# Reordering the projections of a graph layer on TensorE: language quarters between the mixes, two turned chunks, kept copies in halves

## The chip, the cores and the metric

The kernel runs on one core of one Trainium2 chip. The metric is device microseconds of one execution; before the change the median of 3 runs is 516.37 us (514.84 to 516.96).

## The reference

The input x holds 128 graphs of 64 nodes with 512 features. Two layers, each followed by a layer norm over the features:

```python
x = _layernorm(x + einsum('bnf,nm->bmf', x, adj*adj) + bias)
z_l, z_g, v = h @ W_lang.T, h @ W_grav.T, h @ W_V.T        # h = x
A_l = maximum(zn @ zn.T, 0) * not_eye                      # zn: rows of z_l over their norm
A_g = exp(-d2 / (2 sigma^2)) * not_eye                     # d2: squared distances of rows of z_g
K = w_l * row_normalised(A_l * adj) + (1 - w_l) * row_normalised(A_g * adj)
x = _layernorm(x + (K @ v) @ W_O.T)
```

The kernel never forms z_l and z_g. It uses the symmetric matrices L = W.T W of each side, of which it keeps the lower blocks (diagonal blocks halved in part) and symmetrises the small 64 x 64 products later, and it folds W_V and W_O into one matrix M.

## The kernel before, in words

The 128 graphs are worked in 16 groups of 8 graphs; a group is four tiles ("pairs") of 128 rows by 512 features. Each float32 operand is split into a high and a low float16 part, and each product is three float16 matmuls (high x high, low x high, high x low). One pass of the loop, called an iteration here, works on several groups at once: TensorE computes the first layer ("mix") of the next group, the projections, values and Gram matrices of the current group g, and the attention of the group before. Five engines run written-out queues of instructions, each in its own order, and meet through semaphores. The order in each queue is set by hand: functions `iteration` of TensorE (L705), ScalarE (L947), VectorE (L1340) and GpSimd (L1615), and the loop of SyncE (L422), which issues all DMAs.

TensorE, before, in one iteration: mix 0 (L478, two of the four pairs of the next group, 64 x 64 tiles, four at a time); language projections j = 0, 1, 2 (L527; 9, 6 and 3 full 128 x 128 matmuls for the off-diagonal blocks); language quarters (L539; 36 matmuls of 64 x 64 tiles for the diagonal blocks, in three sets of 12, four at a time); mix 1 (the other two pairs); gravity projections 4, 5, 6; the transposes of the kernel matrix K of the group before (`kernel_t`, L648); gravity quarters; attention (L677); value product 0 (L575), Gram products (L597), value products 1 to 3; spread (L641), which overlaps mix 0 of the next iteration.

Eight PSUM banks are shared. Products j = 0 to 7 stand in `unit_bank` (L209), the values in `value_bank` (L210). A bank can be written again only when ScalarE has copied its high part (`p_high` L837, `u_high` L842) and VectorE has written its low part (`p_low` L1125, `u_low` L1115). So project(4) writes a bank that nobody holds, project(5) waits for the first p_low, project(6) for the second, and its last matmul for the third.

Where quarters need the two halves of a diagonal block side by side, SyncE copies parts of the transposed rows to the other 64 partitions (`turn`, L390: four DMAs of 128 or 192 KB for three of four chunks). Also on SyncE's queue, in order, are eight transposes (L372), the copy of the normalised rows y to h for the second residual (`keep_rows`, L375, 1 MB), the turns, the store of the output and the load of x. VectorE's `add_bias` (L1071) overwrites y, so its first use in a group waits for the kept copy (`h_kept`).

VectorE, before, from the top of an iteration: add_bias 0 and 1, row_stats 0 and 1 (L1097), row_moments, then the small steps of the attention rows (`gravities` to `row_factors`), norm_rows 0 and 1 (L1110), scale_rows, sum_sides (L1209, which feeds kernel_t), p_low 0, 1, 2, add_bias 2, p_low 3, add_bias 3 and so on; it closes with similarities (L1170) and u_low 3.

Of the kernel before, what the change touches and what calls it, by code (L numbers as in the profile page):

```python
# [23 lines left out]
F16 = mybir.dt.float16  # L24
# [5 lines left out]
P = 128  # L30
# [28 lines left out]
def resnorm_graph_kernel(nc, x, adj, bias, w_lang, w_grav, w_v, w_o, gate, log_sigma, out):  # L59
# [20 lines left out]
    with ctx:  # L80
# [18 lines left out]
        ht_hi = [sb(f"ht_hi{i}", [P, DC, ROWS], F16) for i in range(2)]  # L99
        ht_lo = [sb(f"ht_lo{i}", [P, DC, ROWS], F16) for i in range(2)]  # L100
        ht_turn = sb("ht_turn", [P, 2, DC - 1, ROWS], F16)
# [51 lines left out]
        l_hi = {s: sb(f"l_{s}_hi", [P, NBLK, P], F16) for s in ("lang", "grav")}  # L153
        l_lo = {s: sb(f"l_{s}_lo", [P, NBLK, P], F16) for s in ("lang", "grav")}
        l_turn = sb("l_turn", [P, 2, 2, DC - 1, P], F16)
# [52 lines left out]
        last_ku_bank = [*front, ps_k, proj[0]]  # L208
        unit_bank = [*proj, ps_t, ps_k, *proj]  # L209
        value_bank = [ps_k, *proj]  # L210
        opening_value_bank = [ps_v, *proj]
# [54 lines left out]
        h_kept = sem("h_kept")  # L266
# [5 lines left out]
        proj_done = sem("proj_done")  # L272
        phi_ready = sem("phi_ready")
# [72 lines left out]
        def _(sp):  # L346
# [17 lines left out]
            def transposes(g):  # L364

                for n, p in enumerate(MIXED):
                    if n == 2 and g is groups[1]:
                        keep_rows(g)
# [6 lines left out]
            def keep_rows(g):  # L375

                sp.wait_ge(h_ready, g.count(4, 4))
                if g is not groups[1]:
                    sp.wait_ge(sum_ready, g.prev().prev().count(4, 4))
                sp.dma_start(h[g.parity][:, :, :], y[:, :, :]).then_inc(h_kept, 16)  # L380

            def turn_weights():

                for side, s in enumerate(("lang", "grav")):
                    for part, (l, ready) in enumerate(((l_hi, wt_hi), (l_lo, wt_lo))):
                        sp.wait_ge(ready, 1 + side)
                        sp.dma_start(l_turn[L, side, part, 0:2, :], l[s][GR, 0:3:2, :]).then_inc(l_turned[side], 16)
                        sp.dma_start(l_turn[GR, side, part, :, :], l[s][L, 1:4, :]).then_inc(l_turned[side], 16)

            def turn(g):  # L390
# [64 lines left out]
        def _(pe):  # L455
# [36 lines left out]
            def project(g, j, first, mixed=None, before=None):  # L492

                c, s = j % 4, ("lang", "grav")[j // 4]
                if j == 0:
                    pe.wait_ge(ht_hi_loaded[g.parity], g.half * 64 + 64)
                    pe.wait_ge(ht_lo_loaded[g.parity], g.half * 64 + 64)
                if first:
                    if j in (0, 4):
# [3 lines left out]
                    if j == 4:  # L503
                        pe.wait_ge(norm_copied, 2)
                elif j < 3:
                    pe.wait_ge(ulo_ready, g.prev().count(4, j + 2))
                if j > 4:
                    pe.wait_ge(plo_ready, g.count(8, j - 4))
                passes = [(k, a, b) for k in range(c + 1, DC)
                          for a, b in ((l_hi, ht_hi), (l_hi, ht_lo), (l_lo, ht_hi))]  # L510
                for n, (k, a, b) in enumerate(passes):
                    if n == len(passes) - 1 and j == 2:
                        pe.wait_ge(ht_turned, g.count(64, 64))
                        if first:
                            pe.wait_ge(l_turned[0], 64)
# [1183 lines left out]
```

## Time and profile before

| | before |
|---|---|
| median of 3 runs | 516.37 us |
| the profiled execution | 517.51 us |
| its span, first to last instruction | 515.7 us |
| mean granted TensorE clock | 0.996 |
| busy: TensorE, VectorE, ScalarE, GpSimd | 502.5, 425.8, 408.2, 256.5 us |
| share of the chain that ended last: TensorE | 84% |

The execution counts what lies around the span too (1.8 us). Busy time of TensorE is modelled at matmul ends, and matmuls overlap, so one matmul shows 0.38 us while a new one starts each 0.216 us; in the timeline the distance from start to start is what counts.

### The profile page before, as it was taken

To read this page: it belongs to the slowest core of one execution; us is meant where nothing else is said; L and a number is where in the kernel's file an instruction comes from. 1 tells how busy PE (TensorE), PEld (TensorE's weight loads), DVE (VectorE), ACT (ScalarE), POOL (GpSimd) and SP (SyncE) were. 2 spreads that over 40 slices of the span, in tenths; PEclk is the share of its full clock that TensorE was granted. 3 is DMA by queue.
4 is the path that set the end of the run, shared out by engine and by line. 5 is a ranking of instruction groups with operands and counts; after the bars stand their busy time and mean duration, and the time that the engine had idled before them with its cause. 6 is when DMAs were issued, how large, how long until landed. Compare 5 with 4: busy or idle time off the path is not lost.

```text
span 515.7 us, 15646 instructions
## 1 busy us (share of the span) xinstructions
PE 502.5 (97%) x5858; PEld 268.9 (52%) x5858; DVE 425.8 (83%) x1006; ACT 408.2 (79%) x844; POOL 256.5 (50%) x344
## 2 busy tenths in 40 slices
PE   9999899999999999999999999999999999999993
PEld 7544454645464544646464645546464645545461
DVE  1667879797898989798998989798988989797585
ACT  0668867878989898989889898889889886947536
POOL 1336365655474655555464655654564746435021
PEclk9999999999999999999999999999999999999998
DMA  8996275593766758574756658675757563646304
GB/s 221 307 155 152 65 176 99 154 196 79 244 117 205 145 168 203 167 189 129 204 105 215 136 174 188 173 193 143 200 106 222 117 202 78 168 124 140 117 3 163
DMA packets 99884, 81.77 MB, mean 159 GB/s; under 512 B 72976, under 2 KB 77328, under 8 KB 97936
## 3 DMA queue, kind: packets, MB, share of 16 engines
q1 hardware_dynamic: 99856, 81.39, 62.7%
q8 instruction: 18, 0.29, 0.2%
q14 instruction: 10, 0.08, 0.1%
HBM read 21.27 MB, written 16.78 MB: 74 GB/s over the span
## 4 chain that ended last, share of the span: by engine, by line
PE 84%; DMA 5%; DVE 4%; SPq 3%; ACT 2%; issue 1%; POOL 1%; POOLq 0%; ACTq 0%; DVEq 0%
PE proj L575 23%; PE proj L527 17%; PE ps_t L597 8%; PE ps_k L575 7%; PE proj L539 6%; PE ps_k L527 6%; DMA x_in<-in_x 5%; PE front L478 4%; PE ps_k L539 4%; PE ps_t L539 2%; PE ps_t L677 2%; PE front L677 2%; PE proj L798 1%; PE ps_v L641 1%; DVE p_lo L1125 1%
## 5 line engine op out<-in xcount | busy, mean ns | idle before, releaser
L1535 POOL TENSOR_TENSOR x_lo<-x_in,x_hi 128x512 f16<-128x512 f32 x60 | 71.1, 1188 | 51.5 <-DVE ks_sb L1209 38.2
L1540 POOL TENSOR_TENSOR h_lo<-y,h_hi 128x512 f16<-128x512 f32 x60 | 69.6, 1180 | 48.5 <-ACT h_hi L831 48.5
L575 PE MATMUL proj<-m_hi,ht_hi 128*64 128x512 f16 x384 | 73.9, 379 | 0.0
L575 PE MATMUL proj<-m_hi,ht_lo 128*64 128x512 f16 x384 | 73.8, 379 | 0.0
L575 PE MATMUL proj<-m_lo,ht_hi 128*64 128x512 f16 x384 | 73.8, 379 | 0.0
L539 PE MATMUL proj<-ht_turn,l_turn 64*64 64x512 f16 x432 | 68.1, 379 | 0.0
L837 ACT ACTIVATE p_hi<-proj 128x512 f16<-128x512 f32 x96 | 51.5, 594 | 18.1 <-PE proj L539 18.1
L1125 DVE TENSOR_TENSOR p_lo<-proj,p_hi 128x512 f16<-128x512 f32 x96 | 60.1, 681 | 4.0 <-ACT p_hi L837 3.7
L597 PE MATMUL ps_t<-p_hi,ht_hi 128*64 128x128 f16 x512 | 43.9, 219 | 3.0 <-DVE p_lo L1125 2.8
L890 ACT ACTIVATE o<-o,nmr,rstd 128x512 f32<-128x512 f32 x60 | 43.9, 803 | 2.4 <-POOL nmr L1561 1.7
L597 PE MATMUL ps_t<-p_lo,ht_hi 128*64 128x128 f16 x512 | 43.8, 219 | 0.0
L597 PE MATMUL ps_t<-p_hi,ht_lo 128*64 128x128 f16 x512 | 43.8, 219 | 0.0
L1078 DVE SCALAR_TENSOR_TENSOR y<-front,xinv,bias_b 128x512 f32<-128x512 f32 x60 | 43.2, 741 | 0.6 <-DMA h<-y 0.4
L885 ACT ACTIVATE o_square<-o,omean 128x512 bf16<-128x512 f32 x60 | 42.7, 717 | 0.4
L821 ACT ACTIVATE x_in<-x_in,xscale 128x512 f32<-128x512 f32 x60 | 42.8, 719 | 0.0
L816 ACT ACTIVATE x_square<-x_in 128x512 bf16<-128x512 f32 x60 | 37.3, 632 | 6.9 <-DMA x_in<-in_x 6.9
L1097 DVE BATCH_NORM_STATS2 stats<-y 128x6 f32<-128x512 f32 x64 | 42.1, 679 | 0.0
L831 ACT ACTIVATE h_hi<-y 128x512 f16<-128x512 f32 x60 | 36.1, 634 | 6.7 <-DVE y L1110 6.6
L827 ACT ACTIVATE x_hi<-x_in 128x512 f16<-128x512 f32 x60 | 37.6, 628 | 0.9
L527 PE MATMUL proj<-ht_hi,l_lang_hi 128*128 128x512 f16 x96 | 36.6, 381 | 0.0
L527 PE MATMUL proj<-ht_hi,l_lang_lo 128*128 128x512 f16 x96 | 36.4, 379 | 0.0
L527 PE MATMUL proj<-ht_lo,l_lang_hi 128*128 128x512 f16 x96 | 36.4, 379 | 0.0
(286 smaller groups left out, 1562.7 us busy)
## 6 DMA issues: line engine op xcount, KB each, us to landing
x_in<-in_x SPq DMA_DIRECT2D x32, 512.0 KB, 7.8
h<-y SPq DMA_DIRECT2D x15, 1024.0 KB, 5.1
out<-o SPq DMA_DIRECT2D x15, 1024.0 KB, 5.3
ht_turn<-ht_hi SPq DMA_DIRECT2D x16, 192.0 KB, 5.0
ht_turn<-ht_lo SPq DMA_DIRECT2D x16, 192.0 KB, 3.3
ht_turn<-ht_hi SPq DMA_DIRECT2D x16, 128.0 KB, 5.0
ht_turn<-ht_lo SPq DMA_DIRECT2D x16, 128.0 KB, 4.1
w_raw_lang<-in_L_gnn_W_lang SPq DMA_DIRECT2D x4, 256.0 KB, 3.5
```

The source lines that it names most:

```text
L527: pe.matmul(unit_bank[j][:, :], a[s][:, blk(k, c), :], b[g.parity][:, k, :], start=(n == 0), stop=False, skip_group_check=True)
L539: return pe.matmul(unit_bank[4 * side + c][cols, :], w, x, start=start, stop=True, skip_group_check=True)
L575: mm = pe.matmul(at[q * N:(q + 1) * N, :], a[g.parity][:, k, rows:rows + N], b[:, k, :], start=(n == 0), stop=(n == len(passes) - 1))
L597: mm = pe.matmul(ps_t[q * N:(q + 1) * N, p * P:(p + 1) * P], t[g.parity][:, c, b * N:(b + 1) * N], a[:, c, b, :, :].rearrange("p s n -> p ...
L821: act.activation(x_in[g.parity][:, p, :], x_in[g.parity][:, p, :], ACT.Copy, scale=xscale[g.parity][:, 0:1]).then_inc(xscaled_ready, 1)
L837: act.activation(p_hi[:, j % 4, :, j // 4, :], by_batch(unit_bank[j]), ACT.Copy).then_inc(phi_ready, 1)
L885: act.activation(o_square[:, p, :], o[:, p, :], ACT.Square, scale=D ** -0.5, bias=omean[:, p:p + 1], accum_out=ovar[:, p:p + 1]).then_inc( ...
L890: act.activation(o[:, p, :], o[:, p, :], ACT.Identity, scale=rstd2[:, p:p + 1], bias=nmr2[:, p:p + 1]).then_inc(out_ready, 1)
L1078: dve.scalar_tensor_tensor(out=y[:, MIXED[p], :], in0=front[p % 2][:, :], scalar=xinv[g.parity][:, 0:1], in1=bias_b[:, :], op0=ALU.mult, o ...
L1125: dve.tensor_tensor(p_lo[:, j % 4, :, j // 4, :], by_batch(unit_bank[j]), p_hi[:, j % 4, :, j // 4, :], ALU.subtract).then_inc(plo_ready, 1)
L1535: pool.tensor_tensor(x_lo[:, p, :], x_in[g.parity][:, p, :], x_hi[:, p, :], ALU.subtract).then_inc(xlo_ready, 1)
L1540: pool.tensor_tensor(h_lo[:, MIXED[n], :], rows[:, MIXED[n], :], h_hi[:, MIXED[n], :], ALU.subtract).then_inc(hlo_ready, 1)
```

## The change

TensorE's order in an iteration becomes: mix 0, language quarters, mix 1, language projections 0, 1, 2, gravity projections 6, 4, 5, kernel_t, gravity quarters, attention, and the rest as it was. The first iteration keeps its quarters behind the projections, with gravity projections 6, 4, 5. Because quarters now open a bank, the start and stop flags, the counts of `proj_done` and the waits move: the quarters wait for the transposes, u_low 2 and t_copy of the group before, and from their second set on for the turned chunks; project(4) waits for the first p_low and project(5) for the second; project(6) for u_low 3. Each set of quarters carries a wait of TensorE on its own earlier matmuls (`quarters_done`). Quarters are distributed so that only chunk 0 and chunk 1 are turned: two DMAs of 128 KB. The kept copy goes behind the turns, in two halves of 512 KB with a semaphore each. VectorE, ScalarE and GpSimd are reordered as the diff shows. Core of the diff:

```diff
-        unit_bank = [*proj, ps_t, ps_k, *proj]
-        value_bank = [ps_k, *proj]
+        unit_bank = [*proj, ps_t, *proj[0:2], ps_k, proj[2]]
+        value_bank = [*proj, ps_k]
...
-            def keep_rows(g):
-                sp.wait_ge(h_ready, g.count(4, 4))
-                if g is not groups[1]:
+            def keep_rows(g, half):
+                pairs = slice(half, PAIRS, 2)
+                sp.wait_ge(h_ready, g.count(4, 2 * half + 2))
+                if half == 0 and g is not groups[1]:
                     sp.wait_ge(sum_ready, g.prev().prev().count(4, 4))
-                sp.dma_start(h[g.parity][:, :, :], y[:, :, :]).then_inc(h_kept, 16)
+                sp.dma_start(h[g.parity][:, pairs, :], y[:, pairs, :]).then_inc(h_kept[half], 16)
...
-                for part, (part_t, loaded) in enumerate(((ht_hi, ht_hi_loaded), (ht_lo, ht_lo_loaded))):
-                    sp.wait_ge(loaded[g.parity], g.half * 64 + 64)
-                    sp.dma_start(ht_turn[L, part, 0:2, :], part_t[g.parity][GR, 0:3:2, :]).then_inc(ht_turned, 16)
-                    sp.dma_start(ht_turn[GR, part, :, :], part_t[g.parity][L, 1:4, :]).then_inc(ht_turned, 16)
+                sp.wait_ge(ht_hi_loaded[g.parity], g.half * 64 + 64)
+                sp.wait_ge(ht_lo_loaded[g.parity], g.half * 64 + 64)
+                sp.dma_start(ht_turn[L, :, :], ht[g.parity][GR, :, 1, :]).then_inc(ht_turned, 16)
+                sp.dma_start(ht_turn[GR, :, :], ht[g.parity][L, :, 0, :]).then_inc(ht_turned, 16)
...
                 transposes(groups[n + 1])
+                turn(groups[n + 1])
                 if n > 0:
-                    keep_rows(groups[n + 1])
-                turn(groups[n + 1])
+                    keep_rows(groups[n + 1], 0)
+                keep_rows(groups[n + 1], 1)
...
-                elif j < 3:
-                    pe.wait_ge(ulo_ready, g.prev().count(4, j + 2))
-                if j > 4:
-                    pe.wait_ge(plo_ready, g.count(8, j - 4))
+                elif j == 6:
+                    pe.wait_ge(ulo_ready, g.prev().count(4, 4))
+                if j in (4, 5):
+                    pe.wait_ge(plo_ready, g.count(8, j - 3))
...
+                if not first:
+                    diagonal_blocks(g, 0, opens=True)
+                    if has_next:
+                        mix_waits(nxt, 1)
+                        pe.sem_inc(mix_clear, 1)
+                        mix(nxt, 1)
                 project(g, 0, first)
...
                 project(g, 2, first, mixed=nxt)
-                diagonal_blocks(g, 0)
                 if first:
+                    diagonal_blocks(g, 0)
...
+                project(g, 6, first)
                 project(g, 4, first)
-                project(g, 5, first)
-                project(g, 6, first, before=before)
+                project(g, 5, first, before=before)
...
+            def opening_waits(g):
+                pe.wait_ge(ht_hi_loaded[g.parity], g.half * 64 + 64)
+                pe.wait_ge(ht_lo_loaded[g.parity], g.half * 64 + 64)
+                pe.wait_ge(ulo_ready, g.prev().count(4, 3))
+                pe.wait_ge(t_ready, g.prev().count(1, 1))
+                pe.sem_inc(banks_clear, 1)
```

ScalarE and VectorE (`iteration`) and GpSimd:

```diff
-                p_high(g, 4, False)
-                if has_square:
-                    x_squares(third, 0)
-                p_high(g, 5, False)
-                p_high(g, 6, False)
-                p_high(g, 7, False)
+                for j in range(4, 8):
+                    p_high(g, j, False)
                 if has_next:
                     if has_square:
+                        x_squares(third, 0)
...
                     h_high(nxt, 3)
+                    if has_split:
+                        x_high(split, 3)
                     t_copy(g, False)
...
                     add_bias(nxt, 1)
+                    u_low(before, 3)
                     row_stats(nxt, 0)
...
                 row_factors(before)
                 if has_next:
+                    add_bias(nxt, 2)
+                p_low(g, 0)
+                if has_next:
                     norm_rows(nxt, 0)
                     norm_rows(nxt, 1)
                 scale_rows(before)
                 sum_sides(before)
-                p_low(g, 0)
                 p_low(g, 1)
                 p_low(g, 2)
-                if has_next:
-                    add_bias(nxt, 2)
                 p_low(g, 3)
...
                     similarities(g)
-                    u_low(g, 3)
...
-                ln2(before)
                 if has_split:
                     x_low(split, 3)
+                ln2(before)
```

In the first iteration GpSimd's first h_low also waits for VectorE's last m_low (`wt_lo`), and u_low 3 moves to the second iteration.

## Rows read from the trace of the kernel before

**Rows 1.** The page, busy time and share of the span of TensorE.

```profile
PE 502.5 (97%) x5858; PEld 268.9 (52%) x5858; DVE 425.8 (83%) x1006; ACT 408.2 (79%) x844; POOL 256.5 (50%) x344
```

**Rows 2.** Waits of TensorE, the costliest one: total us, times, longest.

```profile
PE ps_t L597 <- DVE p_lo L1125: 2.8, 2, 1.8
```

**Rows 3.** Timeline of TensorE, one steady iteration: start, us, line, operation.

```profile
245.81 0.43 PE L641 MATMUL ps_v<-r_sb,w_spread 64*64 64x256 f32 x2
...
246.08 0.38 PE L641 MATMUL ps_v<-r_sb,w_spread 64*64 64x256 f32 x2
...
246.73 0.38 PE L478 MATMUL front<-x_lo,wmix_hi 64*64 64x512 f16 x2
247.04 0.39 PE L527 MATMUL proj<-ht_hi,l_lang_hi 128*128 128x512 f16 x1
247.27 0.38 PE L527 MATMUL proj<-ht_lo,l_lang_hi 128*128 128x512 f16 x1
...
251.03 0.40 PE L539 MATMUL proj<-ht_hi,l_lang_hi 64*64 64x512 f16 x2
...
253.00 0.39 PE L478 MATMUL front<-x_hi,wmix_hi 64*64 64x512 f16 x4
...
255.70 0.38 PE L527 MATMUL proj<-ht_hi,l_grav_hi 128*128 128x512 f16 x1
...
257.64 0.38 PE L648 MATMUL ps_v<-ident,ks_sb 128*128 128x128 f32 x2
...
274.51 0.43 PE L641 MATMUL ps_v<-r_sb,w_spread 64*64 64x256 f32 x2
```

**Rows 4.** Timeline of VectorE, the same iteration (idle before in brackets).

```profile
246.59 0.42 DVE L1170 SCALAR_TENSOR_TENSOR a_sb<-s_sb,ps_v 128x256 f32<-128x256 f32 x1 [0.78 <-PE ps_v L641]
246.92 0.68 DVE L1115 TENSOR_TENSOR uv<-proj,uv 128x512 f16<-128x512 f32 x1
247.52 1.40 DVE L1078 SCALAR_TENSOR_TENSOR y<-front,xinv,bias_b 128x512 f32<-128x512 f32 x2
248.84 1.28 DVE L1097 BATCH_NORM_STATS2 stats<-y 128x6 f32<-128x512 f32 x2
...
252.32 1.00 DVE L1110 TENSOR_SCALAR y<-y,mv,rstd 128x512 f32<-128x512 f32 x2
...
254.29 1.88 DVE L1125 TENSOR_TENSOR p_lo<-proj,p_hi 128x512 f16<-128x512 f32 x3
```

**Rows 5.** First iteration: VectorE's last low parts and TensorE's Gram matmul behind them.

```profile
59.74 1.85 DVE L1125 TENSOR_TENSOR p_lo<-proj,p_hi 128x512 f16<-128x512 f32 x3
...
61.74 0.25 PE L597 MATMUL ps_t<-p_hi,ht_hi 128*64 128x128 f16 x2 [1.83 <-DVE p_lo L1125]
```

**Rows 6.** Timeline of ScalarE: language p_high 0 and 1; t_copy.

```profile
252.57 1.08 ACT L837 ACTIVATE p_hi<-proj 128x512 f16<-128x512 f32 x2 [0.76 <-PE proj L539]
...
266.82 0.60 ACT L848 ACTIVATE t_sb<-ps_t 128x512 f32<-128x512 f32 x1 [0.85 <-PE ps_t L597]
```

**Rows 7.** Timeline of GpSimd: the start of the second layer norm.

```profile
245.91 0.20 POOL L1556 TENSOR_TENSOR ve<-ovar,eps_ln 128x4 f32<-128x4 f32 x1 [1.51 <-ACT o_square L885]
```

**Rows 8.** Timeline of SyncE's queue: last transpose, kept copy, first turn.

```profile
268.74 1.26 SPq L372 DMA_TRANSPOSE ht_lo<-h_lo  x1
270.10 0.54 SPq L380 DMA_DIRECT2D h<-y  x1
270.74 0.63 SPq L396 DMA_DIRECT2D ht_turn<-ht_hi  x1
```

**Rows 9.** DMA issues by line: count, KB each, median us to landing.

```profile
h<-y SPq DMA_DIRECT2D x15, 1024.0 KB, 5.1
...
ht_lo<-h_lo SPq DMA_TRANSPOSE x64, 2.5
```

**Rows 10.** The turned tile (ht_turn): landing of its 64 DMAs.

```profile
DMA to landing us min/median/max: 2.4/4.2/5.3
```

**Rows 11.** The line of the kept copy (L380): landing of its 15 DMAs.

```profile
DMA to landing us min/median/max: 4.9/5.1/5.7
```

More of the change, by code:

```diff
@@ L265, in resnorm_graph_kernel @@
         hlo_ready = sem("hlo_ready")
-        h_kept = sem("h_kept")
+        h_kept = [sem(f"h{half}_kept") for half in range(2)]
         ht_hi_loaded = [sem(f"ht_hi{i}_loaded") for i in range(2)]
@@ L272, in resnorm_graph_kernel @@
         proj_done = sem("proj_done")
+        quarters_done = sem("quarters_done")
+        quarters_clear = sem("quarters_clear")
+        banks_clear = sem("banks_clear")
+        turned_clear = sem("turned_clear")
         phi_ready = sem("phi_ready")
@@ L511, in project @@
                 for n, (k, a, b) in enumerate(passes):
[L512 to L515, printed above, removed]
-                            pe.wait_ge(m_copied, DC)
-                        else:
-                            pe.wait_ge(t_ready, g.prev().count(1, 1))
-                        if mixed:
-                            mix_waits(mixed, 1)
@@ L525, in project @@
                         if before:
                             pe.wait_ge(ks_ready, before.count(1, 1))
-                    pe.matmul(unit_bank[j][:, :], a[s][:, blk(k, c), :], b[g.parity][:, k, :],
-                              start=(n == 0), stop=False, skip_group_check=True)
-            def diagonal_blocks(g, side, attended=None, nxt=None):
+                    mm = pe.matmul(unit_bank[j][:, :], a[s][:, blk(k, c), :], b[g.parity][:, k, :],
+                                   start=(opens and n == 0), stop=not opens, skip_group_check=True)
@@ L551, in diagonal_blocks @@
-                mm.then_inc(proj_done, 2)
+                    quarter(2, L, L, w, x, start=(opens and n == 0))
+                    quarter(3, GR, GR, w, x, start=(n == 0))
+                    quarter(0, GR, L, w, x, start=(opens and n == 0))
+                    mm = quarter(1, L, GR, w, x, start=(opens and n == 0))
+                mm.then_inc(quarters_done, 1)
+                if opens:
+                    pe.wait_ge(ht_turned, g.count(32, 32))
+                    pe.sem_inc(turned_clear, 1)
@@ new lines, in diagonal_blocks @@
+                for n, (w, x) in enumerate(products):
+                    quarter(1, L, L, w, x, start=(opens and n == 0))
+                    quarter(0, GR, GR, w, x, start=(opens and n == 0))
+                    quarter(0, GR, L, w, x, turned=True)
+                    mm = quarter(1, L, GR, w, x, turned=True)
+                if not opens:
+                    mm.then_inc(proj_done, 2)
+                pe.wait_ge(quarters_done, g.count(2, side + 1))
+                pe.sem_inc(quarters_clear, 1)
@@ L1353, in iteration @@
                     row_moments(nxt, 0)
+                else:
+                    u_low(before, 3)
                 gravities(before)
@@ L1455, in _ @@
                 norm_rows(g0, p, into=h[0])
-            dve.memset(hold[:, :], 0.0).then_inc(h_kept, 16)
+            for half in range(2):
+                dve.memset(hold[:, :], 0.0).then_inc(h_kept[half], 16)
+                dve.wait_ge(h_kept[half], 16)
             for k in range(DC):
```

113 lines of the change are left out of this document (58 added, 55 removed).

## The prediction

> **What bounds the kernel now.** I read the page's busy times first, then TensorE's waits, then the timelines of TensorE, VectorE and SyncE's queue over one steady iteration. TensorE is busy for 97% of the span [rows 1], and its costliest wait adds up to 2.8 us in two places [rows 2]: it waits for almost nothing, so its queue sets the time. One iteration runs from the spread at 245.81 to the next at 274.51, 28.70 us [rows 3], and 14 iterations have both a group before and a next group. The reader should look at starts, not at busy time. Within one tile shape a matmul follows the last by about 0.216 us; where the shape changes, mix at 246.73 to projection at 247.04, it takes 0.31, and the next one 0.23 [rows 3], so a change of shape costs 0.115 us. VectorE is the engine to fear: from add_bias at 247.52 to the third p_low its rows stand end to end [rows 4]. What TensorE needs from it has little room: project(5) starts at 255.70 [rows 3] and needs the first p_low, which starts at 254.29 and takes about 0.68, done at 254.97 [rows 4].
>
> **The change, part by part.**
>
> *Changes of shape.* Mixes and quarters have one shape, the projections of both sides another. Today the shape changes at mix to projection and projection to quarters for each side; behind the change the language side's pair is gone: 2 x 0.115 = 0.23 us in 14 iterations and in the last one, 15 x 0.23 = 3.5 us.
>
> *TensorE's nominal order afterwards*, in the times of the iteration shown: mix 0 has its last start at 246.73, so quarters start at 246.95. They take 1.93 (251.03 to 253.00 less the 0.03 of a slow first start [rows 3]), to 248.88; mix 1 three slots, 0.645, to 249.52; a change of shape, 249.64; 18 language matmuls at 0.2157, 3.88, to 253.52; project(6) with 3, 0.65, to 254.17; project(4) with 9, 1.94, to 256.11, where project(5) starts if nothing is late.
>
> *What VectorE must deliver by then.* project(4) now needs p_low 0 at 254.17, project(5) p_low 1 at 256.11. Before, the first p_low was wanted at 255.70 and the second 1.29 later, at 257.00. So both are wanted earlier by 1.5 and 0.9 us, and VectorE's queue ahead of them changes. Let A be the start of add_bias 0. Mix 0 ends at 246.73 + 0.38 = 247.11; from the spread's end (246.08 + 0.38 = 246.46) to similarities at 246.59 it took VectorE 0.13 [rows 3, 4], so A = 247.24, against 247.52 before. From A, by starts [rows 4]: two add_bias 1.32 (247.52 to 248.84); u_low 3, moved in, 0.60 (246.92 to 247.52); row_stats to row_factors 3.48 (248.84 to 252.32); add_bias 2, moved in, half of 1.32, 0.66; p_low 0, moved up, 0.60 (three in 1.88); norm_rows, scale_rows and sum_sides 1.97 (252.32 to 254.29); p_low 1 with its full 0.68. p_low 0 ends at A + 6.74 and p_low 1 at A + 9.31. From the last of three p_low (59.74 + 1.85 = 61.59) to the matmul that waited for it at 61.74 it takes 0.15 [rows 5]. So project(4) can start at 247.24 + 6.89 = 254.13, just in time, and project(5) at 247.24 + 9.46 = 256.70, which is 0.59 us late. This is the term that decides, and the cover is gone: TensorE has nothing else queued. add_bias 2, in the middle of the chain, waits for mix 1 (249.5) and not the other way.
>
> *The kept copy.* Today it is issued at 270.10, ahead of the turns [rows 8], and lands after 5.1 us, 4.9 to 5.7 [rows 9, 11], by 275.2, well ahead of the next add_bias at 247.52 + 28.70 = 276.22. Afterwards it stands behind the turns, and SyncE waits ahead of these until the last transpose has landed, 268.74 + 2.5 = 271.24 [rows 8, 9]. Two issues of 0.63 with gaps of 0.05 put the first half at 272.65. Landing for 512 KB is not in the trace: the shortest turn, 128 or 192 KB, lands in 2.4 [rows 10], 1 MB in 4.9 [rows 11]; on that line 512 KB takes 3.5. Bounds: 2.4 (275.05) and, if each DMA pays the whole queue, 5.1 (277.75). I take 3.5, 276.15, against an unhindered A of 247.24 + 28.70 = 275.94. x_squares 0 moved behind the four p_high lets h_high 2 and the transposes start up to 0.1 earlier, so the copy delays A by some 0.15 us; bounds 0 and 1.8, the nearest rows speaking for under 0.5. The second half is wanted only by add_bias 2, A + 5.40, and is free. The Trainium skill, "DMA: Bandwidth & Descriptors", section on the anatomy of one DMA, fits 2.0 us plus bytes over 436 GB/s, for a queue of another kind. An estimate from that page is 3.2 us for the half, which would leave A at 275.94 and the sum below at +4.8. For the whole copy it gives 4.4 where the trace has 4.9 to 5.7 [rows 11], so I keep the line through the rows.
>
> *The turns.* Wanted from the second set of quarters on, 246.95 + 0.64 = 247.59, in the next iteration 276.3. The second turn, issued at about 271.98, lands after 2.4 to 5.3 [rows 10], 274.4 to 277.3. If late, TensorE waits in the quarters, but it has 0.75 us to wait at project(5) anyway; only what exceeds that costs. Taken at 0, bounds 0 and 0.3.
>
> *Mix 1* needs add_bias 1, A + 1.40 + 0.15 = 248.79 or, with the late copy, 248.94, against 248.88: at most 0.1, swallowed in the same way.
>
> *Extra waits in TensorE's own queue* (quarters_done, banks_clear, turned_clear): the awaited set's last quarter ends 0.38 after its start and the next use is three slots, 0.64, away. No row shows such a wait alone; 0 to 0.1 us each. Those on the language side come ahead of project(5) and are swallowed; the gravity side's could cost up to 1.5 us in 15 iterations. Taken at 0.
>
> *At nothing:* p_high 0, since project(0) now ends at 251.74 and ScalarE sat idle ahead of it [rows 6], long before VectorE comes to p_low 0; x_high 3 ahead of t_copy (into an idle 0.85 [rows 6]); x_low 3 ahead of ln2 (into an idle 1.51 [rows 7]), its price being a later store of the output if that gap closed; p_low 2, 3 and kt_low, wanted 1 us or more after they are there; x_low 0, which waits for sum_sides 1.4 us later, with the transposes of pairs 0 and 1 behind it, since SyncE then idles before those of the others. The first iteration keeps its order with p_low 0 done 0.5 us ahead; its fewer turns and later h_low lie beside waits for other work.
>
> **The sum.** Per iteration -0.23 + 0.59 + 0.15 = +0.51 us. As a check from the other side: spread to A 1.43, late copy 0.15, A to project(5) 9.46, its 6 matmuls 1.29, and 257.64 to 274.51 unchanged, 16.87: 29.20 against 28.70. The second way shows that the saved shape changes don't count: they lie ahead of a point that VectorE sets. 14 x 0.51 = 7.1; the last iteration has no add_bias in VectorE's queue and keeps its -0.23. Together +6.9 us. The profiled execution took 517.51 us, 1.14 above the median of the runs shown; 517.51 + 6.9 = 524.4, and on the median 516.37 + 6.9 = **523.3 us**. Slower.
>
> **Rivals.**
>
> *The chain is shorter than its rows.* If p_low 1 comes 0.6 us earlier from A (a smaller answer time to mix 0, shorter steps in the new order) and the copy is on time, project(5) never waits and the 3.5 us of shape changes are kept: 512.9 us, faster. The point from which it turns is 0.34 us off the chain of 9.46 with a timely copy: then the iteration stays at 28.70. For it: the trace has no iteration in this order, and a gain of 3.5 us is well founded. Against: VectorE's rows leave no gap [rows 4], and A can't come before mix 0 has ended. A chance of 0.12, and 0.12 more for something between, 514 to 519.
>
> *The copy is late by 0.6 us or more*, since the turns' bytes go ahead of it and it now consists of shorter pieces: each tenth adds 14 x 0.1 = 1.4 us; at 0.6 late, 523.3 + 14 x 0.45 = 529.6. For it: turns in today's order land up to 5.3 after issue [rows 10], behind the copy. Against: 256 KB ahead of it instead of 640 KB behind. Chance 0.12.
>
> *Shape changes cost the same in the new order*, so that nothing is saved. Then the nominal start of project(5) is 256.34, its wait 0.36, and the sum is the same but for 0.2 in the last iteration. It can't be told by the time and has no chance of its own.
>
> **How the numbers follow.** The forecast, VectorE's chain with a copy late by 0 to 0.5, has 0.64: 14 x 0.36 - 0.2 = 4.8 to 14 x 0.86 - 0.2 = 11.8, so 521 to 528 us. The range reaches from 515.0, into the in-between case, to 529.0, short of the late copy's middle; left out are the faster rival and about half of the late one. About 0.5%, 2.6 us, is what a measurement of this kernel can tell from no change. Faster by more than that (below 513.8): 0.13; within it: 0.13; slower (above 518.9): 0.74.
>
> **What would show it.** In the profile afterwards: quarters right behind mix 0 without the 0.31 step; a wait of TensorE at the first matmul of project(5) for p_lo, some 0.5 to 0.6 us in each of 14 iterations, the largest total among its waits; VectorE without a gap from add_bias 0 to p_low 1, 9.3 us; add_bias 0 released now and then by the DMA h<-y. Wrong, if TensorE shows no wait at project(5) and iterations of 28.5 us; or if its main wait stands elsewhere, at mix 1 or the second set of quarters.

## The result, and the profile after

The changed kernel took 527.79 us (median of 3 runs, 525.93 to 528.93) against 516.37 before: slower, ratio 1.0205, 95% interval 1.0162 to 1.0248. The spans of the two profiled executions are 526.0 and 515.7 us, 10.3 apart. That distance is split below. One later profiled execution, that of e2_ulow3, took 746.19 us at a granted clock of 0.655, against 0.986 or more in all others, and is left out of that kernel's time.

The page of the changed kernel, busy time of each engine:

```profile
PE 504.7 (96%) x5858; PEld 273.4 (52%) x5858; DVE 437.3 (83%) x1007; ACT 409.2 (78%) x844; POOL 256.4 (49%) x344
```

TensorE has 2.2 us more busy time than in [rows 1], in a span 10.3 longer: it stands still more often. Its waits (what waited, what it waited for, total us, times, longest) say where; the line that was at the top in [rows 2] is down to one wait, in the first iteration.

```profile
PE proj L530 <- DVE p_lo L1150: 6.8, 13, 1.3
PE front L484 <- DVE y L1103: 1.9, 2, 1.5
PE front L484 <- issue: 1.3, 1, 1.3
PE ps_t L620 <- DVE p_lo L1150: 1.1, 1, 1.1
...
PE proj L552 <- DMA ht_turn<-ht: 0.3, 1, 0.3
```

The costliest is a projection for p_lo, 13 times, 0.46 us in most and 1.3 at the longest. To see which projection, the timeline of TensorE in a steady iteration, with the spread that opens the next one, and at the end one matmul of iteration 13 (iterations are counted from 0 here).

```profile
248.59 0.43 PE L664 MATMUL ps_v<-r_sb,w_spread 64*64 64x256 f32 x2
...
249.50 0.38 PE L484 MATMUL front<-x_lo,wmix_hi 64*64 64x512 f16 x2
249.68 0.41 PE L552 MATMUL proj<-ht,l_lang_f 64*64 64x512 f16 x3
...
251.80 0.41 PE L484 MATMUL front<-x_hi,wmix_hi 64*64 64x512 f16 x4
...
257.31 2.12 PE L530 MATMUL proj<-ht,l_grav_f 128*128 128x512 f16 x9
259.88 1.47 PE L530 MATMUL proj<-ht,l_grav_f 128*128 128x512 f16 x6 [0.46 <-DVE p_lo L1150]
...
278.05 0.43 PE L664 MATMUL ps_v<-r_sb,w_spread 64*64 64x256 f32 x2
...
467.78 1.47 PE L530 MATMUL proj<-ht,l_grav_f 128*128 128x512 f16 x6 [1.29 <-DVE p_lo L1150]
```

The 6 matmuls at 259.88 are project(5). The bracket counts from the modelled end of the matmul before; by starts, project(4)'s 9 begin at 257.31 and would give way at 257.31 + 9 x 0.216 = 259.25, so project(5) is 0.63 late. The quarters at 249.68 follow mix 0's last start by 0.18, without the step of 0.31 that [rows 3] had there: the change of shape is gone. The iteration lasts 278.05 - 248.59 = 29.46 us, against 28.70 in [rows 3].

VectorE's timeline from the spread of the same iteration, then three rows from other iterations: add_bias of the next one, add_bias of iteration 12, kernel_scale of iteration 13.

```profile
247.23 1.61 DVE L1177 TENSOR_TENSOR s_sb<-s_sb,t_sb 128x512 f32<-128x512 f32 x1
...
250.25 1.41 DVE L1103 SCALAR_TENSOR_TENSOR y<-front,xinv,bias_b 128x512 f32<-128x512 f32 x2 [0.42 <-PE front L484]
...
255.57 0.17 DVE L1226 TENSOR_TENSOR cfac<-dinv,rk 128x8 f32<-128x8 f32 x1
255.90 0.75 DVE L1103 SCALAR_TENSOR_TENSOR y<-front,xinv,bias_b 128x512 f32<-128x512 f32 x1 [0.16 <-issue]
256.57 0.68 DVE L1150 TENSOR_TENSOR p_lo<-proj,p_hi 128x512 f16<-128x512 f32 x1
...
259.14 1.28 DVE L1150 TENSOR_TENSOR p_lo<-proj,p_hi 128x512 f16<-128x512 f32 x2
...
279.62 1.41 DVE L1103 SCALAR_TENSOR_TENSOR y<-front,xinv,bias_b 128x512 f32<-128x512 f32 x2 [0.33 <-DMA h<-y]
...
427.93 1.41 DVE L1103 SCALAR_TENSOR_TENSOR y<-front,xinv,bias_b 128x512 f32<-128x512 f32 x2 [1.80 <-DMA h<-y]
...
465.86 1.26 DVE L1234 TENSOR_TENSOR ks_sb<-c_sb 128x256 f32<-128x256 f32 x1
```

From add_bias 0 at 250.25 VectorE works with hardly a gap until p_low 1 at 259.14, 8.89 us; p_low 1 ends at about 259.82 and project(5) starts 0.06 later. This is the prediction's chain, and it does set the end. project(4) waits a little too, though no bracket shows it: it would start at 256.47 + 3 x 0.216 = 257.12, and starts 0.19 later, 0.06 after p_low 0 has ended (256.57 + 0.68). Ahead of it add_bias 0 is released by mix 0 or by the kept copy. SyncE's queue: the second turn and the two halves of the copy for iteration 1, for the row at 279.62 and for the one at 427.93; then add_bias 0 of iteration 1 on VectorE, and the landings of all 30 halves:

```profile
98.19 1.35 SPq L402 DMA_DIRECT2D ht_turn<-ht  x1
99.65 1.28 SPq L385 DMA_DIRECT2D h<-y  x2
...
275.62 0.62 SPq L402 DMA_DIRECT2D ht_turn<-ht  x1
276.34 1.28 SPq L385 DMA_DIRECT2D h<-y  x2
...
422.89 1.28 SPq L385 DMA_DIRECT2D h<-y  x2
```

```profile
102.87 1.41 DVE L1103 SCALAR_TENSOR_TENSOR y<-front,xinv,bias_b 128x512 f32<-128x512 f32 x2 [2.01 <-DMA h<-y]
```

```profile
DMA to landing us min/median/max: 3.1/3.8/5.6
```

The first half is issued at 276.34 and frees VectorE at 279.62, 3.28 later; in iteration 12 it takes 427.93 - 422.89 = 5.04. In iteration 1 it takes no longer than usual, 102.87 - 99.65 = 3.22, but it is issued 0.02 after the spread at 99.63, where the one at 276.34 goes 1.71 ahead of its spread.

**Where the 10.3 us lie.** Taking the starts of the spreads from the two timelines:

| stretch | before | after | difference |
|---|---|---|---|
| to the first spread | 72.34 | 70.42 | -1.92 |
| iterations 0, 3 to 11 (10) | 28.70 each | 29.21 to 29.47, mean 29.36 | +6.6 |
| iterations 1, 2, 12, 13 | 29.99, 28.69, 28.67, 28.66 | 30.98, 29.91, 30.69, 30.34 | +5.9 |
| last | 22.77 | 22.46 | -0.31 |

12.5 in the 14 iterations, less 1.92 and 0.31, is the distance of the spans. (Iteration 1 was long before the change too: there the Gram waited 0.95 for p_low.)

### The profile page after: what moved, and what is told of

The parts are those of the page before. It is cut to its first block, busy times and chain, and to the rows that moved or that the text cites. A ratio compares the mean times of both kernels' runs of the same rounds, so it can differ in the third digit from the quotient of the medians.

```text
span 526.0 us, 15732 instructions
## 1 busy us (share of the span) xinstructions
PE 504.7 (96%) x5858; PEld 273.4 (52%) x5858; DVE 437.3 (83%) x1007; ACT 409.2 (78%) x844; POOL 256.4 (49%) x344
## 4 chain that ended last, share of the span: by engine, by line
PE 48%; DVE 24%; DMA 10%; issue 7%; SPq 4%; ACT 3%; POOL 2%; DVEq 1%; POOLq 0%; ACTq 0%
PE proj L598 17%; PE proj L530 7%; PE ps_t L620 7%; DMA h<-y 6%; DVE p_lo L1150 4%; PE proj L552 4%; DVE stats L1122 3%; DVE y L1135 2%; PE ps_k L552 2%; DVE uv L1140 2%; PE proj L826 2%; DMA o<-in_L_gnn_W_O 2%; DVE deg L1208 2%; DMA ht<-h_lo 2%; PE ps_t L700 2%
## 5 line engine op out<-in xcount | busy, mean ns | idle before, releaser
L598 PE MATMUL proj<-m_hi,ht 128*64 128x512 f16 x752 | 118.4, 380 | 0.0
L598 PE MATMUL proj<-m_lo,ht 128*64 128x512 f16 x376 | 72.2, 379 | 0.0
L530 PE MATMUL proj<-ht,l_lang_f 128*128 128x512 f16 x288 | 65.1, 380 | 0.0
L598 PEld LDWEIGHTS proj<-m_hi,ht 128*64 128x64 f16 x752 | 43.1, 110 | 40.8 <-issue 6.1
L530 PE MATMUL proj<-ht,l_grav_f 128*128 128x512 f16 x240 | 57.0, 380 | 6.9 <-DVE p_lo L1150 6.8
L620 PEld LDWEIGHTS ps_t<-p_hi,ht 128*64 128x64 f16 x1024 | 43.4, 110 | 5.4 <-issue 3.0
L620 PE MATMUL ps_t<-p_hi,ht 128*64 128x128 f16 x1024 | 44.7, 219 | 1.3 <-DVE p_lo L1150 1.1
L530 PEld LDWEIGHTS proj<-ht,l_lang_f 128*128 128x128 f16 x288 | 26.9, 98 | 36.6 <-issue 6.6
L620 PE MATMUL ps_t<-p_lo,ht 128*64 128x128 f16 x512 | 43.8, 219 | 0.0
L598 PE MATMUL ps_k<-m_hi,ht 128*64 128x512 f16 x256 | 41.2, 380 | 0.0
## 6 DMA issues: line engine op xcount, KB each, us to landing
o<-in_L_gnn_W_O SPq DMA_DIRECT2D x1, 1024.0 KB, 10.3
```

What stands on the lines that cost most here:

```text
L530: mm = pe.matmul(unit_bank[j][:, :], a[s][:, blk(k, c), :], b[g.parity][:, k, :], start=(opens and n == 0), stop=not opens, skip_group_che ...
L598: mm = pe.matmul(at[q * N:(q + 1) * N, :], a[g.parity][:, k, rows:rows + N], b[:, k, :], start=(n == 0), stop=(n == len(passes) - 1))
L620: mm = pe.matmul(ps_t[q * N:(q + 1) * N, p * P:(p + 1) * P], t[g.parity][:, c, b * N:(b + 1) * N], a[:, c, b, :, :].rearrange("p s n -> p ...
```

## The experiments

The theory to be tested: VectorE's chain from add_bias 0 to p_low 1 gates project(5) and sets the iteration (theory 1 where the expectations count). Rivals: the kept copy, which releases the chain late; the new waits and the turns in TensorE's own queue; GpSimd's x_low 3, now beside VectorE's sum of similarities. All ratios are to the kernel before; all edits but the one of e6_turns are to the changed kernel. What "comes back" is the difference of two ratios, times 516.4 us; each ratio has an interval of 0.2 to 0.6% to either side, so a difference of 1 to 3 us is only as sure as the steps seen in the traces beside it.

### Shortening the chain: e1_plow1, e4_bias2, e2_ulow3

e1_plow1 brings p_low 1 forward, past norm_rows, scale_rows and sum_sides:

```diff
                 p_low(g, 0)
+                p_low(g, 1)
...
                 sum_sides(before)
-                p_low(g, 1)
                 p_low(g, 2)
```

> Theory 1 (VectorE's queue from add_bias 0 to p_low 1 sets the start of project(5)): with p_low 1 right behind p_low 0 it is ready some 7.6 us after add_bias 0 instead of 9.6; the wait at project(5), 0.46 us and more, goes, a wait of about 0.2 to 0.4 at project(4) stays, and some 0.5 to 0.6 us come back in each of 14 iterations: 7 to 8 us less than the changed kernel, about 520 us. Theory 2 (the late kept copy sets most of the loss): project(5) isn't what counts, under 3 us come back. Theory 3 (the added waits of TensorE on itself cost the time): no change, 527 to 528 us.

522.92 us, ratio 1.0115 (1.0058 to 1.0173). TensorE's waits:

```profile
PE front L484 <- DVE y L1103: 1.7, 2, 1.2
...
PE proj L530 <- DVE p_lo L1150: 0.8, 1, 0.8
```

The wait at project(5) is gone from all iterations but 13, and steady iterations come to 28.8 and 29.0 us. So p_low 1 was the gate: 0.90% of 516.4, 4.6 us, come back. That is less than the 7 to 8 expected, since two waits lie just beneath: project(4) for p_low 0 (still 0.19 late in an even iteration, by its start), and mix 1 for add_bias 1 in iterations with a late copy.

e4_bias2 takes add_bias 2 out of the chain again, ahead of both p_low:

```diff
-                if has_next:
-                    add_bias(nxt, 2)
                 p_low(g, 0)
...
                 p_low(g, 2)
+                if has_next:
+                    add_bias(nxt, 2)
```

> add_bias 2 back behind p_low 2. Theory 1: the chain to p_low 0 and p_low 1 is shorter by 0.66 us for the step and some 0.2 for the waits ahead of it; the wait at project(4) goes and that at project(5) shrinks to under 0.2: 0.7 to 0.85 us in each of 14 iterations, 10 to 12 us less than the changed kernel, about 517 us. Theory 2: under 3 us. Theory 3: no change.

517.93 us, ratio 1.0025 (0.9997 to 1.0053): 9.3 us back, a little under the 10 to 12 expected, and no wait for p_lo at a projection is left. VectorE's timeline shows why it is worth more than its 0.66:

```profile
251.19 0.17 DVE L1226 TENSOR_TENSOR cfac<-dinv,rk 128x8 f32<-128x8 f32 x1
251.29 0.69 DVE L1150 TENSOR_TENSOR p_lo<-proj,p_hi 128x512 f16<-128x512 f32 x1
...
253.87 1.28 DVE L1150 TENSOR_TENSOR p_lo<-proj,p_hi 128x512 f16<-128x512 f32 x2
```

p_low 0 starts 0.10 after row_factors' last step, where add_bias 2 started 0.33 after it; with add_bias 0 at 245.87 in this iteration p_low 1 starts 8.00 after it, where it was 8.89. Steady iterations come to 28.6 and 28.7. The 0.23 of the shape changes go for the most part to mix 1, which waits for add_bias 1 and starts 3.23 us after the spread in this iteration instead of the nominal 3.07. The late copies remain, in iterations 1, 2 and 12 (29.67, 29.15, 29.92).

e2_ulow3 puts u_low 3 back behind similarities, out of the chain:

```diff
-                    u_low(before, 3)
...
                     similarities(g)
+                    u_low(g, 3)
```

> u_low 3 back to the end of VectorE's queue. Theory 1: the chain from add_bias 0 to p_low 1 is 0.6 us shorter and add_bias 0 starts up to 0.15 later; about 0.45 to 0.5 us come back in each of 14 iterations, 6 to 7 us, about 521 us. Theory 2: add_bias 0 waits for the copy anyway, so u_low 3 ahead of it fills the wait, and the same 0.4 to 0.6 come back; this run does not tell the two apart, it prices the step. Theory 3: no change.

520.78 us (median of 10 runs), ratio 1.0085 (1.0054 to 1.0115), 6.2 us back, as expected. Here only the time speaks.

### The kept copy: e3_keep0

The first half goes ahead of the turns again:

```diff
                 transposes(groups[n + 1])
-                turn(groups[n + 1])
                 if n > 0:
                     keep_rows(groups[n + 1], 0)
+                turn(groups[n + 1])
```

> First half of the kept copy ahead of the turns. Theory 1: add_bias 0 no longer waits for it; in the usual iteration it starts at most 0.2 us sooner after the spread, and only the four iterations in which the copy was late by 0.7 to 2.0 us gain more: 3 to 6 us less than the changed kernel, 522 to 525 us, and the wait at project(5) stays. Theory 2: more than 6 us come back. Theory 3: no change.

522.83 us, ratio 1.0119 (1.006 to 1.0179): 4.4 us back. TensorE's waits:

```profile
PE proj L530 <- DVE p_lo L1150: 6.3, 12, 1.3
PE proj L552 <- DMA ht_turn<-ht: 1.6, 2, 1.0
```

The wait at project(5) stays, with 0.45 or 0.46 each in the steady iterations: the copy moves the whole chain, but it is not what makes project(5) wait. No wait of add_bias for h is left in the steady iterations. In the odd ones add_bias 0 starts 1.35 after the spread (1.52 to 1.60 in the changed kernel) and the iteration lasts 29.1 instead of 29.3; in the even ones it stays at 1.66 and 29.46. So in steady iterations the copy costs 0.2 us in every second one; most of the gain is in iterations 1, 2 and 12. Iteration 13 stays long, 29.94, although nothing waits for the copy there. The price comes up in the two early iterations, where TensorE now waits 0.5 and 1.0 for the turns.

### Turns and self-waits alone: e6_turns

The kernel before, with two turned chunks in two DMAs, the quarters distributed accordingly and TensorE's waits on its own quarters; its order and the kept copy as before:

```diff
-                for part, (part_t, loaded) in enumerate(((ht_hi, ht_hi_loaded), (ht_lo, ht_lo_loaded))):
...
+                sp.dma_start(ht_turn[L, :, :], ht[g.parity][GR, :, 1, :]).then_inc(ht_turned, 16)
+                sp.dma_start(ht_turn[GR, :, :], ht[g.parity][L, :, 0, :]).then_inc(ht_turned, 16)
...
+                pe.wait_ge(quarters_done, g.count(2, side + 1))
```

> The kernel before with one part of the change alone: two turned chunks, two turn DMAs of 128 KB, quarters distributed as in the change and a wait of TensorE on its own quarters; every order as before. Theory 1: TensorE's queue has the same work, so iterations stay at 28.70 us and the time within 0.4% of before (514.5 to 517). If the self-waits cost time, 0.1 us each, 2 a group, 3 us more: 519 us. If fewer turns alone give the change's earlier first iteration, 1 to 2 us less.

517.14 us, ratio 1.0000 (0.9982 to 1.0017), iterations of 28.70. This part of the change costs nothing and brings nothing. It also speaks on the opening: from the first add_bias (45.63) to the first spread (73.75) it takes 28.12 us, against 28.13 before (44.21 to 72.34) and 27.36 in the changed kernel (43.06 to 70.42). So what the changed kernel gains in this stretch doesn't come from fewer turns.

### GpSimd beside VectorE: e7_pool

x_low 3 goes behind ln2 again, and the first h_low no longer waits for the last m_low:

```diff
-                pool.wait_ge(wt_lo, 2 + DC)
...
+                ln2(before)
                 if has_split:
                     x_low(split, 3)
-                ln2(before)
```

> The changed kernel with two steps of GpSimd undone: x_low 3 behind ln2 again, and no wait for m_low ahead of h_low in the first iteration. If GpSimd's pass over a pair slows VectorE beside it: VectorE's sum of s_sb takes 0.69 us again instead of 1.61 in the steady iterations, and the two m_low beside h_low take 2.2 us instead of 1.4 in the first. Theory 1 for the time: the sum lies ahead of a wait for TensorE and costs nothing, mix 1 comes at most 0.2 later, and the first iteration ends 0.8 us later: 0 to 3 us more than the changed kernel.

529.61 us, ratio 1.025 (1.0213 to 1.0286), which overlaps the changed kernel's. VectorE's sum of similarities in the two kernels (duration in ns min/median/max; first the changed kernel, then e7_pool):

```profile
L1177 DVE TENSOR_TENSOR s_sb<-s_sb,t_sb x15: 693/1606/1618, 69.8 to 484.6; 128x512 f32<-128x512 f32 x15
```

```profile
L1177 DVE TENSOR_TENSOR s_sb<-s_sb,t_sb x15: 691/693/694, 70.5 to 484.0; 128x512 f32<-128x512 f32 x15
```

So the stretching to 1.61 us is x_low's doing, but steady iterations stay at 29.3 and 29.5: it lies ahead of mix 0, which releases add_bias. This rival is out as a cause of the loss in the steady iterations. The first m_low show the same in the opening: two of them take 2.17 us beside h_low again, as they did before, against 1.41 in the changed kernel, and the stretch from the first add_bias (43.06) to the first spread (71.19) is back at 28.13.

### All three together: e5_both, e5b_all

p_low 1 forward, half a copy ahead of the turns and add_bias 2 back, in one kernel (the diffs of e1, e3 and e4):

> Three parts together: p_low 1 behind p_low 0, add_bias 2 back behind p_low 2, first half of the kept copy ahead of the turns; TensorE's order stays that of the change. Theory 1: both low parts are there before project(4) and project(5), no wait of TensorE is left in the steady iterations, and the saved changes of shape show: iterations of 28.45 to 28.6 us against 28.70 before, 510 to 513 us, faster than before. Theory 2 (something in the new order itself costs time, a wait on its own matmuls or a loop step): iterations of 28.7 us or more, 516 us or above.

522.26 us, ratio 1.009 (1.0056 to 1.0123). Theory 1's 510 to 513 us did not come; the time is on theory 2's side, by another cause than it names, and worse than that of e4_bias2 alone, though nothing waits at project(5) in steady iterations. TensorE's waits:

```profile
PE proj L552 <- issue: 3.2, 12, 0.3
...
PE proj L552 <- DVE kt_lo L1145: 1.0, 2, 0.6
```

The matmul that waits is in the last set of gravity quarters, ahead of attention; the two timelines show for what, although the profile names nothing in most iterations:

```profile
261.38 0.37 PE L552 MATMUL proj<-ht,l_grav_f 64*64 64x512 f16 x1 [0.27 <-issue]
```

```profile
260.27 0.68 DVE L1122 BATCH_NORM_STATS2 stats<-y 128x6 f32<-128x512 f32 x1
260.87 0.40 DVE L1145 TENSOR_TENSOR kt_lo<-ps_v,kt_hi 128x256 f16<-128x256 f32 x1
```

kt_low ends at 261.27, 0.11 before the matmul. It stands behind row_stats 2, and TensorE now comes for it earlier.

e5b_all adds e2's edit, u_low 3 back:

> As e5_both, and u_low 3 back at the end of VectorE's queue. If the late start of add_bias 0 in every second iteration (1.66 us behind the spread instead of 1.35) is the loop's step that no long instruction covers, both iterations now start it alike, at 1.7, and the two lengths of iteration become one, about 28.5 us; the time is that of e5_both within 1.5 us. If that late start has another cause, two lengths stay.

522.8 us, ratio 1.0117 (1.0087 to 1.0147). With u_low 3 between similarities and add_bias, add_bias 0 starts 1.76 after the spread in even and odd iterations alike, and both last 29.18, one length as expected, but not the 28.5 expected. So the difference between even and odd ones is not in their work: in the even ones something on VectorE's side costs 0.3 us when no long instruction covers it. The loop's step stands there, two iterations to a pass, and iteration 12, even but behind the loop's end, starts add_bias 0 at 1.46 in e3_keep0, where the even ones inside have 1.66. That the step is the cause is argued from the place; the runs only show that 0.6 us of work hide it.

### Following the wait: e8_ktlow, e9_plow4, e10_window, e11_stats3

e8_ktlow moves kt_low ahead of row_stats 2, on top of e5_both:

```diff
-                    row_stats(nxt, 2)
...
                 kt_low(before)
...
+                    row_stats(nxt, 2)
```

> e5_both with kt_low ahead of row_stats 2. In e5_both the wait had moved to the last set of gravity quarters, which waits for kt_low; VectorE comes to it 0.4 us too late. Theory 1 (VectorE's queue is short of room, and each step moved ahead in it is paid by the next one that TensorE wants): with kt_low 0.6 us sooner that wait goes, iterations of 28.5 to 28.65 us, 514 to 517 us, level with the kernel before or just under it. Theory 2 (the gravity quarters wait for something else in the new order): no change from e5_both, 522 us.

518.89 us, ratio 1.0042 (1.0018 to 1.0066), above the 514 to 517 expected. The wait for kt_lo is gone, and the next is there at once, the value product for p_low 4:

```profile
PE proj L598 <- DVE p_lo L1150: 3.1, 14, 0.2
```

e9_plow4 moves p_low 4 ahead of row_stats 3, on top of e8_ktlow:

```diff
+                p_low(g, 4)
+                if has_next:
                     row_stats(nxt, 3)
...
-                p_low(g, 4)
```

> e8_ktlow with p_low 4 ahead of row_stats 3. In e8_ktlow the last wait of TensorE in the steady iterations is value product 0 for p_low 4, 0.23 us. Theory 1 (VectorE's order, one step after the other): p_low 4 comes 0.6 us or more sooner, the wait goes, iterations of 28.5 to 28.65 us against 28.70 before, 514 to 517 us, just under the kernel before. Against it: row_stats 3 and what follows come later, so the wait may move once more, to the residuals or the Gram products; then 28.8 us or more and 518 us.

523.08 us, ratio 1.01 (1.0063 to 1.0137): worse, and the move of the wait that the expectation had against itself. The wait of 0.2 is exchanged for one of 0.4 to 0.5 in the Gram, for p_low 7. The same instructions stand ahead of p_low 7 as in e8_ktlow, but in this order they take longer: in the iteration shown, from the start of kt_low to the end of p_low 7, 259.28 to 264.63, 5.35 us against 5.00 in e8_ktlow. And without the wait at value product 0 TensorE comes for it 0.3 sooner:

```profile
264.88 0.30 PE L620 MATMUL ps_t<-p_hi,ht 128*64 128x128 f16 x4 [0.53 <-DVE p_lo L1150]
```

e10_window asks whether VectorE simply has too much to do in this stretch: u_low 3 (0.6 us) leaves it, by e2's edit on top of e9_plow4.

> e9_plow4 with u_low 3 back at the end of VectorE's queue, ahead of add_bias 0. In e9_plow4 the wait stands at the Gram products for p_low 7. Window theory: between mix 0 and the Gram products VectorE has a fixed amount of work, which u_low 3 raised by 0.6 us past what fits; no order inside the window helps. With u_low 3 out of it the wait for p_low 7 goes, add_bias 0 starts at 1.76 us, mix 1 is 0.2 to 0.25 late, and iterations are 28.7 to 28.85 us: 516 to 519 us. Order theory (one more step in a wrong place): the wait stays or moves once more, 521 us or more.

524.72 us, ratio 1.0162 (1.0137 to 1.0186); the expected gain did not come. The Gram still waits 0.42 and 0.53 in the steady iterations, 6.8 us in 13 times, as in e9_plow4. VectorE's timeline shows that the time freed is lost at once:

```profile
254.98 0.69 DVE L1150 TENSOR_TENSOR p_lo<-proj,p_hi 128x512 f16<-128x512 f32 x1 [0.60 <-ACT p_hi L865]
...
262.87 0.75 DVE L1243 SCALAR_TENSOR_TENSOR o<-ps_t,ku_scale,h 128x512 f32<-128x512 f32 x1
...
263.54 0.68 DVE L1150 TENSOR_TENSOR p_lo<-proj,p_hi 128x512 f16<-128x512 f32 x1
```

It waits 0.60 for ScalarE's p_high ahead of p_low 1 (0.29 in the same even iterations of e9_plow4), and from there to p_low 7 it works with hardly a gap, with p_low 5 to 7 behind the first residual at 262.87. So the amount of work ahead of p_low 1, where u_low 3 stood, is not the cause. Behind p_low 1, from its release by p_high to the Gram, the amount of work and its order both still count, and this run doesn't tell them apart.

e11_stats3 takes row_stats 3 and the moments out of the way of p_low 5 to 7, on top of e9_plow4:

```diff
-                if has_next:
-                    row_stats(nxt, 3)
-                    row_moments(nxt, 1)
...
+                    row_stats(nxt, 3)
+                    row_moments(nxt, 1)
```

> e9_plow4 with row_stats 3 and its moments behind p_low 7, so 0.9 us less work in VectorE's window ahead of the Gram products. Window theory: the wait for p_low 7 goes, iterations of 28.6 to 28.85 us, 515 to 519 us, unless the later norm_rows and transposes come too late for the turns, which have over 1 us. Order theory: the wait stays or moves, 521 us or more.

542.37 us, ratio 1.051 (1.0466 to 1.0555). The Gram's wait is gone in the steady iterations, as the window theory had it, and a larger one stands at the opening quarters, a move that the order theory allowed, with 521 us or more; neither foresaw this size. The waits of TensorE and of VectorE:

```profile
PE proj L552 <- DVE uv L1140: 18.9, 11, 1.8
```

```profile
DVE y L1135 <- POOL rstd L1578: 15.5, 15, 1.1
DVE p_lo L1150 <- ACT p_hi L865: 13.9, 29, 2.4
```

With the moments late, norm_rows waits up to 1.1 us for GpSimd's rstd, and everything behind it in VectorE's queue is pushed back up to the next group's u_low, for which the quarters at the head of TensorE's new order wait 1.7 to 1.8 us.

None of these kernels is faster than the one before. The best of the new order is e4_bias2, 1.3 us slower by its ratio, with an interval that holds no change. Whether some order of VectorE's queue lets the 3.5 us of shape changes through is open; these runs didn't find one.

## Why the prediction was right, and where its sizes were off

**The mechanism** held: project(5) waits for p_low 1, its cover is gone, the wait is the largest of TensorE's, and the shape changes saved (seen at 249.68) are swallowed ahead of it. e1_plow1 and e4_bias2 show it by taking the wait away. The wait stands in 13 of the 14 iterations (not in 0), 0.46 by its bracket and 0.63 by starts, where 0.5 to 0.6 was forecast. The last iteration kept 0.31 where 0.23 was taken.

**The size** was too small: +12.5 us in the 14 iterations against the +7.1 forecast, with the opening's -1.92 hiding part of that. The profiled execution took 527.79 us; without the 1.92, which the prediction took at nothing, it would have been 529.7, past the range's upper end of 529.0. That the time fell inside the range is in this part luck. Two terms were mis-sized.

*The steady iteration*, +0.66 against +0.51. In the even ones:

| term | predicted | measured |
|---|---|---|
| spread to add_bias 0, late copy included | 1.58 | 1.66 |
| add_bias 0 to project(5) | 9.46 | 9.63 |
| project(5) to the next spread | 18.16 | 18.17 |
| iteration | 29.20 | 29.46 |

The first row is near for another reason than given: in the even iterations it is no late copy (e3_keep0 has the same 1.66 without one) but VectorE starting 0.37 after the end of mix 0 (249.88), not the 0.13 that was taken from similarities behind the spread [rows 3, 4]. In the kernel before, u_low stood between similarities and add_bias, so that no row showed how fast add_bias follows mix 0. In the odd ones it is the copy, as predicted, 1.52 to 1.60. The second row misses the gap ahead of add_bias 2: the prediction summed steps from start to start of [rows 4] and gave the moved instruction no price for its own start, which comes 0.33 after that of row_factors' last step, 0.16 of it idle, where p_low 0 in e4_bias2 starts 0.10 after it. What makes this gap is open. Against it stands that TensorE starts 0.06 after the end of p_low 1, not the 0.15 of [rows 5].

*The kept copy* was taken at 0.15 in each iteration, 2.1 us in all; by e3_keep0 its place behind the turns costs about 4.4. In the steady iterations it is 0.2 in the odd ones and nothing in the even ones. The error is in the others: iterations 1, 2, 12 and 13 are 5.9 us longer than before, 3.3 more than four times the steady 0.66. VectorE's waits for h there are 2.01, 0.88, 1.80 and 0.66, and in the first three even mix 1 waits for add_bias 1 (1.49, 0.43 and 1.31), the place that the prediction allowed 0.1. In iterations 1, 2 and 13 the copy was issued late: 0.02 after the spread, and 1.38 and 1.36 ahead of it, where steady iterations issue it 1.7 to 2.0 ahead; from there to add_bias it took 3.2 to 3.5, near the usual 3.3. Only in iteration 12 was the landing itself slow, 5.0. So the step that was missing is less the length of a half than the moment at which SyncE's queue comes to it, of which one was priced, from a steady iteration. The rival "late by 0.6 us or more" was right in iterations 1, 2 and 12 and nowhere else. Iteration 13 is mostly another matter, told below. What made the landing of iteration 12 long is not settled: it is not bound to the place, since e1_plow1 and e7_pool have no wait for the copy in iteration 12 with the same queue.

Of a half's length in undisturbed iterations the prediction left two values, 3.5 by the line through [rows 10, 11] and 3.2 as an estimate from the Trainium skill, "DMA: Bandwidth & Descriptors", the section on the anatomy of one DMA. Measured is 3.28 from issue to add_bias in a steady odd iteration, and 3.1 to 3.2 for the landing of the first half there, 3.8 to 3.9 for the second: for the first half, which alone was wanted early, the estimate from the Trainium skill was nearer. The half that took 5.0 is far from both values.

**Taken at nothing.** The turns landed in 2.3 to 3.1 us instead of the 2.4 to 5.3 of [rows 10], with no 1 MB copy ahead of them any more (in e6_turns, with it ahead, the same 128 KB took 2.3 to 5.7); they cost one wait of 0.3. e6_turns shows that fewer turns and the self-waits are free in the order before. The opening was not nothing: 0.77 us of its gain come from GpSimd's h_low staying clear of m_low, as e7_pool shows, and 1.15 stand already at the first add_bias (44.21 before, 43.06 after). ScalarE's first pass over x, ahead of that, waits for the load of x and starts at 28.61 before and 27.20 after; that the change has a part in these 1.15 is not shown, and the first spread lies between 69.4 and 71.1 in the changed kernel, e1_plow1, e3_keep0 and e4_bias2. And x_low 3 "into an idle 1.51" [rows 7] was priced for GpSimd alone, while the VectorE instruction beside it went from 0.69 to 1.61. There it was hidden; in iteration 13 the same kind of overlap, h_low beside ks_sb, stretched ks_sb from 0.42 to 1.26 right in the chain, and project(5) waited 1.29 there, 0.83 more than elsewhere, in e3_keep0 and e7_pool as well. That is the larger part of what iteration 13 has above the steady ones (30.34 against 29.36).

## What to carry to other kernels

When TensorE's order is tightened so that it comes earlier for another engine's result, price that engine's whole queue from its last release to the result, with a gap for each moved instruction and the time in which it answers a release when no other work covers it; what is saved ahead of that point is lost. Then look at the second and third latest as well: here four reorderings of VectorE in a row (e5_both, e8_ktlow, e9_plow4, e11_stats3) each removed the wait aimed at and brought out another, of 0.2 to 1.8 us. A transfer that was far ahead and is now just in time is to be priced by its latest issues and slowest landings, not by the usual ones.

## What the runs showed of the hardware

In these traces a VectorE instruction whose two inputs both lie in SBUF is stretched by a GpSimd pass beside it. GpSimd's timeline of the changed kernel for the two cases, the steady one and iteration 13:

```profile
247.13 1.16 POOL L1565 TENSOR_TENSOR x_lo<-x_in,x_hi 128x512 f16<-128x512 f32 x1
...
465.51 2.62 POOL L1570 TENSOR_TENSOR h_lo<-y,h_hi 128x512 f16<-128x512 f32 x2 [3.40 <-ACT h_hi L859]
```

x_lo starts 0.10 ahead of the sum of similarities and keeps its 1.16; the sum ends 0.55 after x_lo has, and takes 1.61 instead of 0.69. ks_sb, 0.35 behind the start of h_lo, takes 1.26 instead of 0.42. The p_low behind it, with one input from PSUM, run at their usual 1.28 for two although h_lo lasts until 468.13. The Trainium skill, "SBUF — State Buffer", section "Who interferes with whom", has this: an instruction of VectorE with two SBUF inputs competes with a GpSimd instruction that reads SBUF, and one with at most one such input, outside the modes that use two ports, doesn't. By the same section of the Trainium skill the shared ports are an exclusive lock, and the order of issue decides who is held up. The trace agrees: the two that came second, the sum and ks_sb, took 0.92 and 0.84 longer, and the p_low took no longer.
